# A vision-transformer block on one core: queries, keys and values from fp16 halves, and GpSimd's all-reduce ahead of the second norm's roots

## The chip, the cores and the metric

One core of one Trainium2 chip runs the whole program in one launch. The metric is the device time of an execution in microseconds. Before the change three runs gave 1093.47, 1098.73 and 1099.78, so the median is 1098.73. The core has a matrix engine (PE, its weight loads shown as PEld), a vector engine (DVE), a scalar engine (ACT), GpSimd (POOL), and SyncE (SP), which here only issues DMAs. They work on their own queues of instructions and meet at semaphores.

## The reference, cut to what matters

```python
h = einsum('bhid,oi,od->bho', x, weighted_sum, weight)     # 8 x 512 tokens of 256, from (8, 512, 256, 4)
h = concatenate([cls_tok, h], axis=1)                      # 513 tokens a sequence
h = h + attention(layernorm(h))
h = h + moe(layernorm(h))                                  # 8 experts, top 2, SiLU gate

def attention(x):                                          # over the 16 HEADS of one token, not over tokens
    q, k, v = (x @ w_qkv.T + b_qkv).reshape(B, N, 3, 16, 16)
    p = softmax(einsum('bnhd,bngd->bnhg', q, k) / 16)
    out = einsum('bnhg,bngd->bnhd', p, v)                  # then transposed, reshaped, times w_out, plus b_out
```

## The kernel before, in words

The program has three stages: attention with the routing (`attend_stage`, up to about 620 us), the experts (`expert_stage`), and the sum of the expert rows with h (`combine_stage`). The change lies in the first alone.

**Steps.** Tokens go in tiles of 128, two tiles to a pair. Pair 0 is the class token's tile (CLS) alone, pairs 1 to 16 hold the others. Every engine's program is one loop over i from -1 to LAST+1 = 18, which I call steps. In step i an engine does for pair i the attention proper, for pair i+1 (`early`) the queries, keys and values, for pair i+2 (`ahead`) the token matmuls and the first norm, for pair i-3 (`atts`) the output projection and the residual, and for pair i-4 (`z2s`) the second norm and the router. Steps 1 to 16 are full ones. The order in each queue is written out by hand.

**PE in a full step**: `transpose_z1` of both tiles of the next pair (L693) through one bank, so that the second waits for ACT's copy of the first (`copy_z1t`, L579); `logits` in four groups (L706 with kst, qst), each of which needs DVE's maxima (`largest`, L959) of the group before last in the program's order: the wait is `max_done`; between them `queries` (L758), `keys` (L767), `tokens` (L785), `transpose_z2` (L671) and `turn_max` (L724, waits for all eight maxima). Then `make_v` (L775), tokens, `route` (L810), and `keyed` (L706 with qst, kst) in four groups of two exponentials each, with `values` (L750) and the output projection (L797) between them. A group of `keyed` waits until the exponentials two groups back have read its banks.

**ACT**: copies of z1t, in odd steps `split_high` of one expert's weights (L620), the high fp16 half of queries and keys (`high`, L585), then eight exponentials (L596).

**DVE**: normalisation, maxima 0 and 1, `second_norm` (L1009), in odd steps `weight_scale` (L1086 to L1092), maxima 2 and 3, `low` (L950) for the queries, the other maxima, `low` for the keys, then the first norm's statistics and `layer_norm` (L945), in even steps `weight_size` (L1082), in odd steps `split_low` (L1096), then `copy_v` (L973), two `reorder` copies (L1078), and `residual` (L996 to L1000) for each of two tiles.

**GpSimd**: 1/sqrt for both norms by a power, `root` (L494, L496) and `root2` (L502, L504), the indirect scatters of routed rows (L513), and in the even steps 0 to 14 `weight_max` (L520): a partition all-reduce of the largest weight of an expert, which `weight_scale` of the next odd step waits for. In its queue it stands last in the step, behind both `root2`, which wait for the residual's statistics at the end of the step.

Of the kernel before, what the change touches and what calls it, by code (L numbers as in the profile page):

```python
# [15 lines left out]
NH, HD = 16, 16  # L16
# [190 lines left out]
def attend_stage(nc, banks, kept, x_t, cls, tok_w, tok_ws, w_qkv, b_qkv, w_o, b_o, w_router, w_gu, h, att_dram,  # L207
# [9 lines left out]
    with ExitStack() as ctx:  # L217
# [8 lines left out]
        wqk = sb("wqk", [P, KC, 2, 2, P])  # L226
        wv = sb("wv", [P, KC, C])
# [11 lines left out]
        mags = sb("mags", [P, 2, 3, 2])  # L239
        qk_scale = sb("qk_scale", [P, 4, 2])  # L240
# [6 lines left out]
        z1t = sb("z1t", [P, KC, 2 * P])  # L247
# [66 lines left out]
        stats_done, eps_added, rstd_done, z1_done = sem("stats_done"), sem("eps_added"), sem("rstd_done"), sem("z1_done")  # L314
        z1t_done, z1t_copied = sem("z1t_done"), sem("z1t_copied")
# [172 lines left out]
        def _(pool):  # L488
# [33 lines left out]
            pool.memset(half[:, :], -0.5).then_inc(filled, 1)  # L522
            pool.memset(qs1[:, :, :], 0.0).then_inc(staged, 1)
# [16 lines left out]
            pool.tensor_copy(id16[:, :], id32[:, :]).then_inc(cast, 1)  # L540
# [17 lines left out]
        def _(act):  # L558
# [12 lines left out]

            def copy_z1t(g, tau):
                n = pair_of(g)[tau]
                act.wait_ge(z1t_done, nth(n) + 1)
                wait(act, v_done, 2 * g)
                src = Z1T_BANK[:, 0:KC * P].rearrange("p (c m) -> p c m", c=KC)
# [46 lines left out]
            act.wait_ge(masks_stored, 16 * 4)  # L623
            for i in range(-1, LAST + 2):
# [19 lines left out]
                if not full:  # L644
                    for n in ahead[1:2]:
                        copy_h(n)
                    for n in atts:
                        copy_attt(n)
                    for x in todo:
                        exponent(i, x)  # L650
                    for n in z2s:
                        row_copy(n)
                else:
                    for n in ahead[1:2]:
                        copy_h(n)
                    for b, x in enumerate(todo):
                        exponent(i, x)
                        if b in (5, 7):
                            for n in atts[b // 2 - 2:b // 2 - 1]:
                                copy_attt(n)  # L660
                    for n in z2s:
                        row_copy(n)

        @block.tensor
        def _(pe):
# [87 lines left out]
            def queries(g, c):  # L753
                if c == 0:
                    pe.wait_ge(z1t_copied, through(g))
                    wait(pe, v_copied, 2 * g)
                for k in range(KC):
                    last = pe.matmul(QV_BANK[:, c * 2 * P:(c + 1) * 2 * P], wqk[:, k, 0, c, :], z1t[:, k, :], start=k == 0, stop=k == KC - 1)  # L758
                if c == 1:
                    last.then_inc(q_done, 1)  # L760

            def keys(g, c, y_before, rl_before):
                if c == 0:
                    wait(pe, h2_done, y_before)
                    wait(pe, rl_read, rl_before)
                for k in range(KC):
                    last = pe.matmul(KY_BANK[:, c * 2 * P:(c + 1) * 2 * P], wqk[:, k, 1, c, :], z1t[:, k, :], start=k == 0, stop=k == KC - 1)  # L767
                if c == 1:
                    last.then_inc(k_done, 1)

            def make_v(g, v):
                pe.wait_ge(q_split, 2 * g + 2)
                wait(pe, v_copied, 2 * g + v)
                for k in range(KC):
                    last = pe.matmul(QV_BANK[:, v * C:(v + 1) * C], z1t[:, k, v * P:(v + 1) * P], wv[:, k, :], start=k == 0, stop=k == KC - 1)  # L775
# [51 lines left out]
            pe.wait_ge(consts, 16)  # L827
            pe.wait_ge(qk_ready, 1)
# [97 lines left out]
        def _(dve):  # L926
# [13 lines left out]
            def layer_norm(n):  # L940
# [3 lines left out]
                wait(dve, z1t_done, u - 1)  # L944
                dve.tensor_scalar(z1[:, s, :], h[:, n, :], mv[:, s, 0:1], rstd[:, s, 1:2], ALU.subtract, ALU.mult).then_inc(z1_done, 1)  # L945

# [23 lines left out]
            def copy_v(g, v):  # L970
                dve.wait_ge(v_done, 2 * g + v + 1)
                wait(dve, v_stored, 16 * 2 * g)
                dve.tensor_tensor(vs[:, v, :], QV_BANK[:, v * C:(v + 1) * C], bv[:, :], ALU.add).then_inc(v_copied, 1)  # L973
# [135 lines left out]
            for k in range(KC):  # L1109
                dve.tensor_reduce(mags[:, 0, k, :], raw[:, k, 0:2 * C].rearrange("p (t c) -> p t c", t=2), AX.X, ALU.max,  # L1110
                                  apply_absolute_value=True).then_inc(mags_done, 1)
            dve.tensor_reduce(mags[:, 0, 2, :], bqk[:, :, :], AX.X, ALU.max, apply_absolute_value=True).then_inc(mags_done, 1)
            for k in range(KC):
                dve.tensor_copy(wv[:, k, :].rearrange("p (g d) -> p g d", g=NH), raw[:, k, 2 * C:].rearrange("p (d g) -> p g d", g=NH))
# [6 lines left out]
            chain.link(dve.tensor_scalar(inv, size, 2.0 / QS, 2.0 ** -9, ALU.mult, ALU.max))  # L1121
            chain.link(dve.reciprocal(up, inv))
            dve.scalar_tensor_tensor(att_scale[:, :], inv[:, 0:1], SCALE, inv[:, 1:2], ALU.mult, ALU.mult)
            for t in range(2):
                for k in range(KC):
                    for c in range(2):
                        dve.tensor_scalar(wqk[:, k, t, c, :].rearrange("p (d h) -> p d h", d=HD),
                                          raw[:, k, t * C:(t + 1) * C].rearrange("p (h c d) -> p c d h", c=2, d=HD)[:, c, :, :],
                                          up[:, t:t + 1], None, ALU.mult)
                last = dve.tensor_scalar(bqk[:, t, :], bqk[:, t, :], up[:, t:t + 1], None, ALU.mult)  # L1130
            last.then_inc(qk_ready, 1)
            layer_norm(CLS)
            dve.wait_ge(tok_in, 16 * 2)
# [5 lines left out]
            for i in range(-1, LAST + 2):  # L1139
# [53 lines left out]
                if not full:  # L1193
                    for n in atts:
                        residual(n)
                if early:
                    if i == -1:
                        dve.wait_ge(masks_stored, 16 * 4)
                    reorder(i + 1, qs1, q_stacked, qst, q_ordered)
                if early:  # L1200
                    reorder(i + 1, ks1, k_stacked, kst, k_ordered)
                if full:
# [331 lines left out]
```

## Time and profile before

| | before |
|---|---|
| median of 3 runs | 1098.73 us |
| profiled execution, its own time | 1098.9 us |
| span of its trace | 1096.6 us |
| PE / PEld busy | 81% / 67% |
| DVE / ACT / POOL busy | 49% / 33% / 19% |
| granted TensorE clock, mean of the span | 0.895 |

The span runs from the first to the last instruction; 2.3 us of the execution's time lie around it. Busy time of PE is modelled at its ends, so the distance from one start to the next tells what a matmul costs. A granted clock of 1.00 is 2.4 GHz, 0.50 is 1.2 GHz. The step from one first `transpose_z1` to the next takes 29.9 to 31.6 us for the full even steps from 4 on, and 37.1 to 38.1 us for the odd steps 5 to 13.

### The profile page before, as it was taken

The page shows a single profiled execution, that of the slowest core. Times are in us where ns is not written, and L with a number is a line of the kernel's source. Part 1 is how long each engine was busy: PE and PEld are TensorE (multiplying, and loading weights), DVE is VectorE, ACT ScalarE, POOL GpSimd, SP SyncE. Part 2 cuts the span into 40 slices and gives each one's busy share as a digit, 9 for nine tenths or more (in the row PEclk, how much of TensorE's full clock was granted, in tenths as well). Part 3 has the DMA queues.
Part 4 walks back from the last instruction along what each step waited for, and adds up shares of the span by engine and source line. Part 5 has one row for each costly group of instructions (what it writes and reads, how often), then busy time and mean ns, then how long its engine had stood idle before and what let it go on. Part 6 is the DMA issues. An engine that isn't in the chain of part 4 may idle for free. (4 is left out here: it accounts for less than half of the span.)

```text
span 1096.6 us, 20838 instructions
## 1 busy us (share of the span) xinstructions
PE 893.1 (81%) x6430; PEld 733.5 (67%) x6431; DVE 533.9 (49%) x1285; ACT 366.0 (33%) x695; POOL 207.0 (19%) x303
## 2 busy tenths in 40 slices
PE   0889998998989989899667532999999999999920
PEld 0667776786767767678456222888888888888810
DVE  5377765766757667576642340333332333333326
ACT  0123334333343333433322111444444444444410
POOL 2010010130411304013030421122222222222210
PEclk9889999998999989999776555999999999999965
DMA  5445463544635446343321026641111111111029
GB/s 165 125 111 167 108 181 82 138 134 112 198 80 143 127 111 197 81 133 99 78 89 48 30 76 240 260 179 59 59 58 48 58 49 54 58 56 58 13 100 361
DMA packets 143542, 123.97 MB, mean 113 GB/s; under 512 B 82968, under 2 KB 118079, under 8 KB 140272
## 3 DMA queue, kind: packets, MB, share of 16 engines
q1 hardware_dynamic: 132256, 101.97, 32.0%
q0 software_dynamic: 6976, 16.89, 4.3%
q10 hardware_dynamic: 4240, 4.20, 1.1%
q8 instruction: 41, 0.67, 0.3%
q14 instruction: 29, 0.24, 0.1%
HBM read 68.72 MB, written 42.58 MB: 101 GB/s over the span
## 5 line engine op out<-in xcount | busy, mean ns | idle before, releaser
L1373 DVE SCALAR_TENSOR_TENSOR hid<-bank,bu,sg 128x256 f32<-128x256 f32 x160 | 77.4, 484 | 217.8 <-ACT sg L1331 217.8
L1395 PE MATMUL bank<-zt,gu 128*128 128x256 f16 x640 | 175.5, 274 | 3.1 <-DMA down<-in_w_down 3.1
L1396 PE MATMUL bank<-zt,gu 128*128 128x256 f16 x640 | 175.5, 274 | 0.0
L1397 PE MATMUL bank<-zt,gu 128*128 128x256 f16 x640 | 175.4, 274 | 0.0
L1406 PE MATMUL bank<-down,hid 128*128 x640 | 159.9, 383 | 0.0
L1331 ACT ACTIVATE sg<-bank,bg,inv_scale 128x256 f32<-128x256 f32 x160 | 90.2, 564 | 179.0 <-PE bank L1397 150.7
L750 PE MATMUL bank<-vb,prob 128*128 128x96 f32 x1026 | 137.8, 285 | 0.5 <-ACT prob L596 0.5
L1310 POOL DMA_INDIRECT expert_out<-yw,zg x80 | 78.8, 985 | 309.7 <-ACT yw L1339 297.5
L750 PEld LDWEIGHTS bank<-vb,prob 128*128 128x128 f32 x1026 | 129.8, 199 | 7.0 <-issue 1.4
L785 PE MATMUL bank<-wtok,xs 128*128 128x256 f32 x512 | 134.3, 406 | 0.0
L1406 PEld LDWEIGHTS bank<-down,hid 128*128 128x128 f32 x640 | 112.2, 190 | 11.3
L785 PEld LDWEIGHTS bank<-wtok,xs 128*128 128x128 f32 x512 | 99.2, 203 | 14.9 <-issue 0.6
L959 DVE TENSOR_REDUCE nmx<-bank 128x4 f32<-128x512 f32 (+1 forms) x129 | 82.7, 682 | 28.8 <-PE bank L706 28.4
L596 ACT ACTIVATE prob<-bank,att_scale 128x512 f32<-128x512 f32 (+1 forms) x129 | 81.3, 681 | 37.3 <-PE bank L706 37.1
L513 POOL DMA_INDIRECT routed<-zx,slot x66 | 66.2, 1003 | 41.8 <-issue 22.9
L1396 PEld LDWEIGHTS bank<-zt,gu 128*128 x640 | 63.0, 98 | 15.2
L1395 PEld LDWEIGHTS bank<-zt,gu 128*128 x640 | 63.0, 98 | 13.6 <-issue 4.9
L1397 PEld LDWEIGHTS bank<-zt,gu 128*128 x640 | 63.0, 98 | 7.6
L1363 DVE SCALAR_TENSOR_TENSOR ye<-bank,inv_scale,bd 128x256 f32<-128x256 f32 x80 | 35.0, 480 | 62.2 <-PE bank L1406 62.2
L706 PE MATMUL bank<-kst,qst 56*128 56x128 f16 x513 | 28.9, 239 | 41.5 <-DVE nmx L959 34.6
L706 PEld LDWEIGHTS bank<-kst,qst 56*128 56x128 f16 x513 | 16.4, 102 | 63.0 <-DVE nmx L959 41.8
L1346 ACT ACTIVATE zt<-bank 128x1024 f16<-128x1024 f16 x40 | 40.9, 1023 | 50.2 <-PE bank L1428 50.2
(164 smaller groups left out, 1088.6 us busy)
## 6 DMA issues: line engine op xcount, KB each, us to landing
xs<-in_x_t SPq DMA_DIRECT2D x32, 512.0 KB, 7.5
zg<-routed SPq DMA_DIRECT2D x40, 258.0 KB, 2.7
gu_in<-in_w_gu SPq DMA_DIRECT2D x8, 1024.0 KB, 7.3
gu_halves<-gu SPq DMA_DIRECT2D x8, 1024.0 KB, 5.3
gu<-gu_halves SPq DMA_DIRECT2D x8, 1024.0 KB, 5.6
eo<-expert_out SPq DMA_DIRECT2D x8, 1024.0 KB, 14.1
qs<-hl SPq DMA_DIRECT2D x102, 64.0 KB
ks<-hl SPq DMA_DIRECT2D x102, 64.0 KB
```

The lines of the kernel that those rows point to most:

```text
L513: pool.indirect_dma_start(out=routed[:, :], out_offset=bass.IndirectOffsetOnAxis(ap=slot[0:r, g % 2, t, k:k + 1], axis=0), in_=zx[0:r, s0 ...
L596: act.activation(prob[:, x % PR, :, :].rearrange("p j m -> p (j m)")[:, 0:cols], L_BANK[x % 2][:, 0:cols], ACT.Exp, scale=att_scale[:, :]) ...
L750: last = pe.matmul(dst, prob[:, x % PR, j, :], pair, start=True, stop=True)
L785: last = pe.matmul(H_BANK[:, 0:C], xs[:, n % XR, c * P:(c + 1) * P], wtok[:, c, :], start=c == 0, stop=c == XC - 1)
L959: dve.tensor_reduce(nmx[:, at_:at_ + blocks], L_BANK[x % 2][:, 0:blocks * P].rearrange("p (j m) -> p j m", j=blocks), AX.X, ALU.max, negat ...
L1310: pool.indirect_dma_start(out=expert_out[:, :], out_offset=bass.IndirectOffsetOnAxis(ap=zg[:, s, t, ROW - 1:ROW].bitcast(U32), axis=0), in ...
L1331: act.activation(sg[:, c, :], GU_BANK[c][:, 0:TR], ACT.Silu, scale=inv_scale[:, bass.ds(e, 1)], bias=bg[:, bass.ds(e * MC + c, 1)]).then_i ...
L1373: dve.scalar_tensor_tensor(hid[:, s % 2, c, :], GU_BANK[c][:, TR:2 * TR], bu[:, bass.ds(e * MC + c, 1)], sg[:, c, :], ALU.add, ALU.mult).t ...
L1395: pe.matmul(dst, hi, z_hi, start=k == 0, stop=False)
L1396: pe.matmul(dst, hi, z_lo, start=False, stop=False)
L1397: last = pe.matmul(dst, lo, z_hi, start=False, stop=k == KC - 1)
L1406: last = pe.matmul(Y_BANK[t][:, 0:C], hid[:, s % 2, c, t * P:(t + 1) * P], down[:, bass.ds(e * (MC * C) + c * C, C)], start=c == 0, stop=c ...
```

## The change

Three things, all in `attend_stage`.

1. The normalised tile z1 is split into two fp16 halves, z1h (high, made on ACT, `z1_halves`) and the rest (made on DVE, `z1_rest`). PE transposes four fp16 blocks of a tile in place of two fp32 ones, and `copy_z1t` copies 512 fp16 numbers a partition in place of 256 fp32 ones. `z1_halves` stands behind the second and the fourth exponential of a full step, `z1_rest` behind each of the two `reorder`.
2. The weights of queries, keys and values are split into two fp16 halves before the loop; every product with them becomes three fp16 matmuls (high by high, high by low, low by high) in place of one fp32 one. The value weights get a scale of their own, taken out again in `copy_v`.
3. GpSimd's `weight_max` stands ahead of the two `root2` of its step; its cast of the identity to fp16 moves ahead of the two memsets of its start.

```diff
+            pool.wait_ge(consts, 16)
+            pool.tensor_copy(id16[:, :], id32[:, :]).then_inc(cast, 1)
             pool.memset(qs1[:, :, :], 0.0).then_inc(staged, 1)
...
+                if i >= 0 and i % 2 == 0 and (e := i // 2) < E:
+                    weight_max(e)
                 for n in att_tiles(i):
                     root2(n)
-                if i >= 0 and i % 2 == 0 and (e := i // 2) < E:
-                    weight_max(e)
...
+            def z1_halves(n):
+                u = nth(n)
+                act.wait_ge(z1_done, u + 1)
+                wait(act, z1t_done, u - 1)
+                act.activation(z1h[:, u % 2, 0:C], z1[:, u % 2, :], ACT.Copy).then_inc(z1_high, 1)
...
+            z1_halves(CLS)
...
                     for b, x in enumerate(todo):
                         exponent(i, x)
+                        if b in (1, 3):
+                            for n in ahead[b // 2:b // 2 + 1]:
+                                z1_halves(n)
...
-                pe.wait_ge(z1_done, u + 1)
+                pe.wait_ge(z1_low, u + 1)
...
-                for c in range(KC):
-                    last = pe.transpose(Z1T_BANK[:, c * P:(c + 1) * P], z1[:, u % 2, c * P:(c + 1) * P], id32[:, :])
+                for c in range(2 * KC):
+                    last = pe.transpose(Z1T_BANK[:, 0:KC * P].bitcast(F16)[:, c * P:(c + 1) * P], z1h[:, u % 2, c * P:(c + 1) * P], id16[:, :])
...
-                    last = pe.matmul(QV_BANK[:, c * 2 * P:(c + 1) * 2 * P], wqk[:, k, 0, c, :], z1t[:, k, :], start=k == 0, stop=k == KC - 1)
+                    dst = QV_BANK[:, c * 2 * P:(c + 1) * 2 * P]
+                    pe.matmul(dst, wqk[:, k, 0, 0, c, :], z1t[:, k, :], start=k == 0, stop=False)
+                    pe.matmul(dst, wqk[:, k, 0, 0, c, :], z1t[:, KC + k, :], start=False, stop=False)
+                    last = pe.matmul(dst, wqk[:, k, 0, 1, c, :], z1t[:, k, :], start=False, stop=k == KC - 1)
...
+            def z1_rest(n):
+                u = nth(n)
+                dve.wait_ge(z1_high, u + 1)
+                dve.tensor_tensor(z1h[:, u % 2, C:2 * C], z1[:, u % 2, :], z1h[:, u % 2, 0:C], ALU.subtract).then_inc(z1_low, 1)
...
             for t in range(2):
                 for k in range(KC):
...
                     for c in range(2):
-                        dve.tensor_scalar(wqk[:, k, t, c, :].rearrange("p (d h) -> p d h", d=HD),
...
+                        chain.link(dve.tensor_scalar(ordered[:, c, :, :], src[:, c, :, :], up[:, t:t + 1], None, ALU.mult))
...
+                    chain.link(dve.tensor_copy(wqk[:, k, t, 0, :, :], full_))
+                    chain.link(dve.tensor_tensor(wqk[:, k, t, 1, :, :], full_, wqk[:, k, t, 0, :, :], ALU.subtract))
...
+            for k in range(KC):
+                chain.link(dve.tensor_scalar(worder[:, :].rearrange("p (g d) -> p g d", g=NH), raw[:, k, 2 * C:].rearrange("p (d g) -> p g d", g=NH),
+                                             up[:, 2:3], None, ALU.mult))
+                chain.link(dve.tensor_copy(wv[:, k, 0, :], worder[:, :]))
+                chain.link(dve.tensor_tensor(wv[:, k, 1, :], worder[:, :], wv[:, k, 0, :], ALU.subtract))
+            dve.tensor_copy(mags[:, 0, 0, 0:1], inv_v[:, :]).then_inc(qk_ready, 1)
             layer_norm(CLS)
+            z1_rest(CLS)
```

Keys and values are changed as the queries are.

## Rows read from the trace of the kernel before

**Rows 1.** Stretches: step 9, step 12, part of step 16 (from:to, length, busy, PEclk).
```profile
315.50:353.10 37.60, 31.56 (x226) 24.98 (x224) 24.97 (x75) 13.34 (x26) 3.83 (x10) 0.91 0.44 117
422.60:452.70 30.10, 28.86 (x216) 23.26 (x217) 20.99 (x42) 11.33 (x24) 10.86 (x15) 1.00 0.52 155
559.00:590.00 31.00, 22.37 (x131) 18.44 (x131) 8.72 (x20) 7.56 (x15) 8.91 (x10) 0.51 0.10 35
```

**Rows 2.** Waits, 60 to 560 us: who waited for whom, total, times, longest.
```profile
DVE h L996 <- PE bank L797: 46.6, 21, 3.3
PE bank L706 <- DVE nmx L959: 28.5, 10, 4.3
DVE gmax L1086 <- POOL gmax L520: 24.4, 6, 4.5
```

**Rows 3.** Timeline of step 9: start, us, engine, line, operation, [idle before].
```profile
315.46 0.38 PE L693 MATMUL bank<-id,z 128*128 128x128 f32 x2
323.15 0.38 POOL L520 PARTITION_ALL_REDUCE gmax<-gmax  x1 [6.29 <-issue]
323.56 0.15 DVE L1086 TENSOR_SCALAR gmax<-gmax 128x1 uint32<-128x1 uint32 x1 [4.45 <-POOL gmax L520]
325.87 0.61 PE L706 MATMUL bank<-kst,qst 56*128 56x128 f16 x8 [4.33 <-DVE nmx L959]
332.19 0.27 PE L724 MATMUL bank<-id,nmx 128*32 128x128 f32 x1
```

**Rows 4.** Timeline of step 3, PE and DVE.
```profile
119.61 0.38 PE L693 MATMUL bank<-id,z 128*128 128x128 f32 x2
122.53 0.14 DVE L1086 TENSOR_SCALAR gmax<-gmax 128x1 uint32<-128x1 uint32 x1
130.37 0.27 PE L724 MATMUL bank<-id,nmx 128*32 128x128 f32 x1 [0.41 <-DVE nmx L959]
```

**Rows 5.** Timeline of step 12, GpSimd.
```profile
441.16 0.57 POOL L496 TENSOR_TENSOR rstd<-rstd,half 128x1 f32<-128x1 f32 x1
449.97 0.22 POOL L502 TENSOR_SCALAR rstd<-mv 128x1 f32<-128x1 f32 x1 [8.24 <-DVE mv L1000]
```

**Rows 6.** Timeline of the start.
```profile
14.33 1.03 DVE L1127 TENSOR_SCALAR wqk<-gu_in,qk_scale 128x128 f32<-128x128 f32 x4
20.34 0.25 POOL L494 TENSOR_SCALAR rstd<-mv 128x1 f32<-128x1 f32 x1 [7.24 <-issue]
25.66 3.75 PE L758 MATMUL bank<-z1t,wqk 128*128 128x256 f32 x8 [2.20 <-ACT z1t L579]
```

**Rows 7.** Timeline of step 12, PE.
```profile
423.61 0.41 PE L693 MATMUL bank<-id,z 128*128 128x128 f32 x2 [0.56 <-ACT z1t L579]
424.49 1.99 PE L758 MATMUL bank<-z1t,wqk 128*128 128x256 f32 x8
426.42 0.40 PE L706 MATMUL bank<-kst,qst 56*128 56x128 f16 x8
432.79 0.27 PE L724 MATMUL bank<-id,nmx 128*32 128x128 f32 x1 [0.23 <-DVE nmx L959]
```

**Rows 8.** Timeline of the expert stage, PE at full clock.
```profile
809.47 0.27 PE L1397 MATMUL bank<-zt,gu 128*128 128x256 f16 x1
809.58 0.27 PE L1395 MATMUL bank<-zt,gu 128*128 128x256 f16 x1
```

**Rows 9.** Groups of instructions, 60 to 570 us: busy us, mean ns of one.
```profile
L609 ACT ACTIVATE zx<-zx 128x512 f16<-128x512 f16 x24 | 13.7, 620 | 0.0
L579 ACT ACTIVATE z1t<-bank 128x256 f32<-128x256 f32 x30 | 11.5, 383 | 41.9 <-PE bank L693 41.9
L604 ACT ACTIVATE zx<-z 128x256 f16<-128x256 f32 x26 | 9.4, 420 | 5.5 <-DVE z L1009 5.5
L1015 DVE SCALAR_TENSOR_TENSOR zx<-z,zx 128x256 f16<-128x256 f32 x26 | 9.8, 417 | 0.0
```

**Rows 10.** Timeline of step 9, its second half, ACT, DVE and PE.
```profile
340.92 1.26 ACT L596 ACTIVATE prob<-bank,att_scale 128x512 f32<-128x512 f32 x2 [0.49 <-PE bank L706]
344.25 0.41 DVE L945 TENSOR_SCALAR z<-h,mv,rstd 128x256 f32<-128x256 f32 x1 [1.00 <-POOL rstd L496]
345.63 0.40 PE L706 MATMUL bank<-qst,kst 58*128 58x128 f16 x8
```

More of the change, by code:

```diff
@@ L246, in attend_stage @@
         z1 = sb("z1", [P, 2, C])
[L247 removed]
+        z1h = sb("z1h", [P, 2, 2 * C], F16)
+        z1t = sb("z1t", [P, 2 * KC, 2 * P], F16)
         hl = sb("hl", [P, 2, 2, 2, 2 * P], F16)
@@ L644, in _ @@
                 if not full:
+                    for n in ahead[0:1]:
+                        z1_halves(n)
                     for n in ahead[1:2]:
                         copy_h(n)
+                        z1_halves(n)
                     for n in atts:
@@ L657, in _ @@
                         exponent(i, x)
+                        if b in (1, 3):
+                            for n in ahead[b // 2:b // 2 + 1]:
+                                z1_halves(n)
                         if b in (5, 7):
@@ L766, in keys @@
                 for k in range(KC):
-                    last = pe.matmul(KY_BANK[:, c * 2 * P:(c + 1) * 2 * P], wqk[:, k, 1, c, :], z1t[:, k, :], start=k == 0, stop=k == KC - 1)
+                    dst = KY_BANK[:, c * 2 * P:(c + 1) * 2 * P]
+                    pe.matmul(dst, wqk[:, k, 1, 0, c, :], z1t[:, k, :], start=k == 0, stop=False)
+                    pe.matmul(dst, wqk[:, k, 1, 0, c, :], z1t[:, KC + k, :], start=False, stop=False)
+                    last = pe.matmul(dst, wqk[:, k, 1, 1, c, :], z1t[:, k, :], start=False, stop=k == KC - 1)
                 if c == 1:
@@ L774, in make_v @@
                 for k in range(KC):
-                    last = pe.matmul(QV_BANK[:, v * C:(v + 1) * C], z1t[:, k, v * P:(v + 1) * P], wv[:, k, :], start=k == 0, stop=k == KC - 1)
+                    dst, high_ = QV_BANK[:, v * C:(v + 1) * C], z1t[:, k, v * P:(v + 1) * P]
+                    pe.matmul(dst, high_, wv[:, k, 0, :], start=k == 0, stop=False)
+                    pe.matmul(dst, high_, wv[:, k, 1, :], start=False, stop=False)
+                    last = pe.matmul(dst, z1t[:, KC + k, v * P:(v + 1) * P], wv[:, k, 0, :], start=False, stop=k == KC - 1)
                 last.then_inc(v_done, 1)
@@ L827, in _ @@
             pe.wait_ge(consts, 16)
+            pe.wait_ge(cast, 1)
             pe.wait_ge(qk_ready, 1)
@@ L972, in copy_v @@
                 wait(dve, v_stored, 16 * 2 * g)
-                dve.tensor_tensor(vs[:, v, :], QV_BANK[:, v * C:(v + 1) * C], bv[:, :], ALU.add).then_inc(v_copied, 1)
+                dve.scalar_tensor_tensor(vs[:, v, :], QV_BANK[:, v * C:(v + 1) * C], inv_v[:, :], bv[:, :], ALU.mult, ALU.add).then_inc(v_copied, 1)
             def normalize(g, tau):
@@ L1109, in _ @@
             for k in range(KC):
[L1110 removed]
+                dve.tensor_reduce(mags[:, 0, k, :], raw[:, k, :].rearrange("p (t c) -> p t c", t=3), AX.X, ALU.max,
                                   apply_absolute_value=True).then_inc(mags_done, 1)
[L1112 to L1114 removed]
+            dve.memset(mags[:, 0, 2, 2:3], 0.0)
+            dve.tensor_reduce(mags[:, 0, 2, 0:2], bqk[:, :, :], AX.X, ALU.max, apply_absolute_value=True).then_inc(mags_done, 1)
             dve.tensor_copy(bv[:, :].rearrange("p (g d) -> p g d", g=NH), raw_bv.rearrange("p (d g) -> p g d", g=NH)).then_inc(v_ready, 1)
@@ L1120, in _ @@
             chain.link(dve.tensor_scalar(size.bitcast(U32), bound.bitcast(U32), 0x7F800000, None, ALU.bitwise_and))
-            chain.link(dve.tensor_scalar(inv, size, 2.0 / QS, 2.0 ** -9, ALU.mult, ALU.max))
+            chain.link(dve.tensor_scalar(inv[:, 0:2], size[:, 0:2], 2.0 / QS, 2.0 ** -9, ALU.mult, ALU.max))
+            chain.link(dve.tensor_scalar(inv[:, 2:3], size[:, 2:3], 2.0 / QS, 2.0 ** -60, ALU.mult, ALU.max))
             chain.link(dve.reciprocal(up, inv))
+            dve.tensor_copy(inv_v[:, :], inv[:, 2:3])
             dve.scalar_tensor_tensor(att_scale[:, :], inv[:, 0:1], SCALE, inv[:, 1:2], ALU.mult, ALU.mult)
@@ L1193, in _ @@
                 if not full:
+                    for n in ahead:
+                        z1_rest(n)
                     for n in atts:
@@ L1199, in _ @@
                     reorder(i + 1, qs1, q_stacked, qst, q_ordered)
+                if full:
+                    for n in ahead[0:1]:
+                        z1_rest(n)
                 if early:
                     reorder(i + 1, ks1, k_stacked, kst, k_ordered)
+                if full:
+                    for n in ahead[1:2]:
+                        z1_rest(n)
                 if full:
```

24 lines of the change are left out of this document (13 added, 11 removed).

## The prediction

> **What bounds the kernel now.** I read the page first, then the stretches between one `transpose_z1` and the next, then the waits, then the timelines of single steps. PE is the busiest engine, and a step in which nothing goes wrong shows what that means: step 12 has 28.9 us of PE work in 30.1 us at full clock [rows 1]. The odd step 9 has the same work to do and takes 37.6 us. What it has more is a hole: DVE stands 4.45 us in front of `weight_scale` until GpSimd's all-reduce is done, the maxima are queued behind it, and PE's third group of logits stands 4.33 us for them [rows 3]. The all-reduce itself takes 0.38 us; ahead of it lie 6.29 us in which GpSimd waits for nothing that the profile shows, though the value it reduces was ready long before. That is preparation which begins only when the instruction's turn comes, and its turn comes behind the two `root2` at the end of the step. Six steps have this wait, 24.4 us in all, and PE's waits for maxima add up to 28.5 us [rows 2]. They are the odd steps 5 to 15: up to step 2 there is no `root2`, so in step 3 DVE reaches L1086 with no wait [rows 4]. Behind each hole the granted clock falls to 0.50 for a while (mean 0.91 over step 9) [rows 1].
>
> So the even steps are PE's, the odd ones GpSimd's, DVE's and then PE's.
>
> **The products.** A fp32 product of 256 columns is two PE instructions here: four products of `queries` stand as x8, from 424.49 to the next start at 426.42, 1.93 us [rows 7]. A fp16 matmul of 256 columns comes every 0.11 us [rows 8]. Twelve of them take 1.31 us; with the 0.2 us that the queries' 1.93 hold over eight even intervals of 0.216, 1.51. So queries and keys save 0.42 us each, and each `make_v` (half as much work) 0.22. Four fp16 transposes for two fp32 ones I cost at nothing: PE's part is small against the wait for ACT there.
>
> **The chain at the step's start.** Transpose, copy, transpose, copy, queries is a chain through one bank. The copy is 383 ns now; the nearest row for 512 fp16 numbers is 620 ns, read from SBUF; between 383 and 620, I take 0.60, so two copies add 0.43 us, of which nothing is covered: PE already waits 0.56 us for the first copy [rows 7, 9]. In an even step this eats the saving of the queries. The keys' 0.42 and the first `make_v`'s 0.22 stay. The second `make_v` stands between two groups of `keyed` with a wait for the exponentials behind it, so its saving becomes wait. Even step: -0.6 us (bounds 0 and -1.5), six of them from 4 to 14: -3.8.
>
> **The new work on ACT and DVE.** `z1_halves` is like L604, 420 ns, and `z1_rest` like L1015, 417 ns [rows 9]. On DVE 0.84 us a step stand ahead of the residual, which waits for PE anyway (46.6 us in all) [rows 2]: covered. On ACT the first stands in a hole of 0.49 us that the exponentials have [rows 10]: covered. The second must wait for z1 of the step's second tile. In even steps it is ready in time. In odd ones it is not: the fourth exponential ends at 342.18 and z1 at 344.66 [rows 10], because `split_low` and the routing stand ahead of `layer_norm` on DVE. Behind this wait stand exponentials 5 to 8. They start at 345.1 in place of 343.2, the pair ends at 346.3, and PE's last `keyed`, which started at 345.63 and needs them, starts 0.7 us later. Odd step, second half: +0.7 - 0.2 = +0.5.
>
> **The swap, first half of odd steps.** With the maximum ready in time, step 9 should look like step 3, where the turn of the maxima came 10.76 us after the first transpose [rows 4]; plus 0.73 for the second norm, which step 3 has not, plus 0.21 for one longer copy ahead of the first logits: 11.7. DVE and ACT (`weight_scale`, `split_high`, `high`, `low`, maxima, in a row) pace this half, so the faster products give nothing in it. But the all-reduce now stands ahead of the roots. In step 12 the last `root` ends at 441.73; 6.3 later the all-reduce runs, to 448.4. Does GpSimd need as much to come back to ordinary instructions? The only row that shows it is the start: 7.24 us without a shown wait between the first all-reduce and the first root [rows 6]. Then the `root2` that could start at 449.97 [rows 5] starts at 455.6, the second ends at 457.4, and step 13, begun at 452.5, has its second norm 1.3 us late: 13.0. Bounds: no return at all gives 11.7, 7.24 gives 13.0; forward loads of the same kind took 6.3 [rows 3], which would give 0.1 to 0.4 late, and the row of the start fell while DMAs were dense, so I take the middle, 12.35. Step 9 has 332.19 - 315.46 = 16.73 [rows 3]; its wait is 0.38 longer than the mean of the six (24.4/6), so 16.35. The gain is 4.0 in the first half, 3.5 for the step, six times: -21 (at the bounds -17 and -25).
>
> The Trainium skill (GPSIMD Engine Reference, 2.1 Instruction dispatch) says that the first call of a freshly loaded GpSimd kernel pays a load of its code of about 6 us (5.95 measured there), unseen in the profile. With that figure for the way back as well, the second norm would hardly be late and the sum would come to about 1076. The trace agrees on the way in (5.8 to 6.3 us in eight cases) and has 7.24 for the one return it shows.
>
> **The clock.** Holes of some 2 and 1.4 us remain in the odd steps (PE waits for maxima 2 and 3, then 4 and 5). The clock may fall there as it does now; in step 9 that cost 0.8 of the 16.7 us, since DVE was late anyway. The wait at the start of every step grows. I add 2.5 us (0 to 8).
>
> **The start.** Ahead of the loop DVE gets 4 x (2 scalings of 0.26 [rows 6], a cast, a subtraction) and 2 x (scaling, cast, subtraction) in place of 8 scalings and 2 copies, with a wait behind each link: 9 us of work against 4. DVE had 4.75 us idle until the first root, so half is covered. GpSimd's identity cast waits for its DMA, and the two memsets, which ran at once, end 4 us later, which delays the preparation of its first all-reduce by 2. z1 of CLS is then done near 25.8 in place of 22.6; ACT's table load of 1.3, half and rest, and longer copies follow: first queries at 29.9, not 25.66 [rows 6]. Products at half clock save twice as much (0.9 us for the queries), and the rests ahead of the reorders in steps -1 and 0 add 1 us each. Together +3.5 (2 to 6). Steps 1 to 3: nothing.
>
> **The sum.** +3.5 - 3.8 - 21 + 2.5 = -18.8 on the profiled 1098.9: 1080. The median of the runs, 1098.73, is the same within 0.2.
>
> **Rivals.** (a) *A wait in place of the one removed*: GpSimd's return takes longer than 7.24, or the held exponentials cost more than 0.7. Every microsecond of return beyond 7.24 costs one in each odd step, and near 10.6 nothing is left of the swap. At 9.2 with the start at +6: 1098.9 + 6 - 3.8 - 9 + 2.5 = 1094. For it: both stand ahead of the critical second norm and exponentials. Against: forward loads never took more than 6.3. 0.17. (b) *More than the sum*: quick return, no falls of clock in the odd steps, and the last full step at full clock. There PE ran at 0.51 over 31 us [rows 1] and was busy throughout the last 15, worth 7.5 us. -2.5 - 4 - 7.5: 1066. 0.20. (c) *Slower, by the clock*: the longer chain at the step's start, with PE waiting twice for ACT's copies, leaves each full step with one more stretch at 1.2 GHz. The stretches behind today's holes are 6.8 us long, which loses 3.4 in an even step and about 2.6 in an odd one: 1080 + 36 = 1116. It decides from six such stretches on. For it: two even steps (8 and 10) had a short one right behind this chain. Against: 4, 6, 12 and 14 had none. 0.07. The Trainium skill (TensorE: Matmul & The Clock Gate, HAM oscillation) says that waits between bursts of matmuls bring the engine back to its low clock; the trace agrees behind each of the six holes. (d) That three fp16 matmuls cost more than one fp32 product is excluded by the x8 [rows 7] and the interval [rows 8].
>
> **The numbers.** The forecast has 0.56 (1072 to 1089 of its own), (a) 0.17, (b) 0.20, (c) 0.07. What can be told from no change here is about 1%, 11 us, so faster is below 1087.8: 0.76; the same 0.17; slower 0.07. The range takes the forecast, most of (a) and (b): 1064 to 1095.
>
> **What would show it.** Right: no wait at `weight_scale`; `turn_max` near 12.3 us behind the first transpose in odd steps; a gap of 6 to 7 us on GpSimd behind each all-reduce; x12 fp16 in 1.5 us; a wait of about 2 us of ACT ahead of the second `z1_halves` in odd steps and 0.7 of PE; even steps at 29.4; first queries near 30 us. Wrong: a second norm that waits over 2 us for `root2`, or even steps with a clock below 1.00.

## The result, and the profile after

Twenty runs of the changed kernel have their median at 1090.58 us (1084.67 to 1096.88), twenty of the kernel before at 1099.83. The ratio is 0.9914, with a 95% interval from 0.9892 to 0.9935: faster by 9 us, where I had forecast 19. The sign and the range held, but the gain is just under half of the forecast. By the line that the prediction itself drew at 1% (1087.8 us), the changed kernel is among what can't be told from no change, which had a chance of 0.17. So the forecast was wrong. In short: the odd steps 5 to 13 gained what was forecast; the start lost 8 us in place of 3.5, and step 1, which had been put at nothing, lost 6.

The profiled execution took 1094.13 us, span 1091.9, so it lies 3.5 above its own median, and against the profiled 1098.9 of before the two traces can explain 4.8 us of the 9. From the page, its totals and its clock line:

```profile
PE 872.0 (80%) x6700; PEld 716.7 (66%) x6701; DVE 554.0 (51%) x1334; ACT 383.9 (35%) x728; POOL 208.3 (19%) x303
...
PEclk9877999999999999999766555999999999999975
```

Nothing in the totals tells what happened; steps do. The starts of the steps (first transpose to first transpose, step 16 by its first logits) in both traces, rounded to 0.1 us, so that a difference can be off by 0.1:

| | start before | start after | after - before | its change over the step |
|---|---|---|---|---|
| first transpose of all | 22.8 | 31.0 | +8.2 | |
| step 1 | 62.7 | 70.7 | +8.0 | **+6.0** |
| step 2 | 93.7 | 107.7 | +14.0 | +0.5 over steps 2 and 3 |
| step 4 | 149.7 | 164.2 | +14.5 | -0.5 |
| step 5 | 179.5 | 193.5 | +14.0 | -3.0 |
| step 9 | 315.5 | 323.8 | +8.3 | -3.9 |
| step 10 | 353.1 | 357.5 | +4.4 | -0.6 |
| step 15 | 520.7 | 517.5 | -3.2 | +0.1 |
| step 16 | 557.1 | 554.0 | -3.1 | -1.2 to its last `values` |

The odd steps 5 to 13 gained 18.5 us (3.0, 3.1, 3.9, 4.3, 4.2), as forecast. The even steps 6 to 14 lost 1.3 together, where about 3 were to be gained. And 14 us had been lost before step 2 began, where I had put 3.5.

Stretches of the trace after (from:to, length, busy with counts, PEclk, DMA share, GB/s): step 1 in three parts and whole, then steps 4, 9 and 10, and the end of step 15.

```profile
70.70:80.00 9.30, 6.21 (x48) 4.10 (x48) 7.45 (x14) 3.69 (x5) 0.38 (x1) 0.63 0.55 155
80.00:93.40 13.40, 11.27 (x84) 8.24 (x82) 10.11 (x20) 3.57 (x9) 1.65 (x4) 1.00 0.30 70
93.40:107.10 13.70, 13.70 (x75) 12.97 (x75) 4.32 (x5) 3.93 (x7) 0.00 (x0) 0.50 0.79 260
70.70:107.70 37.00, 31.78 (x208) 25.91 (x208) 22.30 (x39) 11.19 (x19) 2.03 (x5) 0.72 0.54 161
164.20:193.50 29.30, 27.33 (x234) 22.26 (x234) 21.44 (x43) 12.37 (x26) 2.74 (x7) 1.00 0.40 120
323.80:357.50 33.70, 28.06 (x241) 22.57 (x240) 25.81 (x77) 14.49 (x28) 4.34 (x11) 1.00 0.50 132
357.50:388.40 30.90, 28.85 (x232) 22.87 (x233) 21.50 (x44) 12.45 (x26) 10.44 (x14) 0.94 0.48 148
536.70:554.00 17.30, 16.71 (x116) 14.71 (x115) 8.80 (x17) 6.49 (x12) 0.79 (x2) 0.70 0.48 126
```

Step 9 has no fall of the clock left (1.00; 0.91 in [rows 1]), and step 4 ran in 29.3 us as forecast. Step 10 has 0.94: 3.4 us at 1.2 GHz. Step 1 has one stretch of 13.7 us in which PE was busy from end to end and the granted clock was 0.50, that is 1.2 GHz. The same stretch of step 1 before is this:

```profile
72.00:85.40 13.40, 12.61 (x81) 9.41 (x80) 9.94 (x20) 3.63 (x9) 1.65 (x4) 1.00 0.30 69
85.40:93.70 8.30, 8.30 (x87) 7.86 (x82) 5.28 (x6) 3.79 (x6) 0.00 (x0) 1.00 0.50 124
```

The same products took 8.3 us at full clock: that is where 5.4 of step 1's 6 us went. What PE did ahead of the fall, timeline of after, and then of before:

```profile
91.05 0.40 PE L724 MATMUL bank<-qst,kst 58*128 58x128 f16 x8 [1.12 <-DMA qst<-mxs]
92.80 0.40 PE L724 MATMUL bank<-qst,kst 58*128 58x128 f16 x8 [0.59 <-ACT prob L607]
93.13 3.54 PE L768 MATMUL bank<-vb,prob 128*128 128x96 f32 x16
```

```profile
83.37 0.40 PE L706 MATMUL bank<-qst,kst 58*128 58x128 f16 x8
...
85.12 0.40 PE L706 MATMUL bank<-qst,kst 58*128 58x128 f16 x8 [0.29 <-ACT prob L596]
```

Two waits of `keyed`, 1.12 us for the reorder's DMA and 0.59 for ACT's exponentials, and then the low clock. Before, PE came straight from the token matmuls to the first of the two (they end at 83.29), and the second wait was 0.29 long. With the faster products PE gets to `keyed` 19.2 us behind the step's first transpose (91.05 - 1.12 - 70.73), before 20.7 (83.37 - 62.66), and it waits there instead.

The first half of step 9, which answers to [rows 3]:

```profile
318.45 0.38 POOL L524 PARTITION_ALL_REDUCE gmax<-gmax  x1 [5.87 <-issue]
...
323.85 0.39 PE L711 MATMUL bank<-id,z1h 128*128 128x128 f16 x4
324.27 0.60 ACT L590 ACTIVATE z1t<-bank 128x512 f16<-128x512 f16 x1 [1.81 <-PE bank L711]
325.01 0.38 PE L711 MATMUL bank<-id,z1h 128*128 128x128 f16 x4 [0.78 <-ACT z1t L590]
325.88 0.25 POOL L506 TENSOR_SCALAR rstd<-mv 128x1 f32<-128x1 f32 x1 [7.05 <-issue]
326.08 0.28 PE L777 MATMUL bank<-z1t,wqk 128*128 128x256 f16 x1 [0.36 <-ACT z1t L590]
327.50 0.40 PE L724 MATMUL bank<-kst,qst 56*128 56x128 f16 x8
327.83 0.41 DVE L1042 TENSOR_SCALAR z<-h,mv,rstd 128x256 f32<-128x256 f32 x1 [0.47 <-POOL rstd L508]
328.16 0.15 DVE L1119 TENSOR_SCALAR gmax<-gmax 128x1 uint32<-128x1 uint32 x1
336.00 0.27 PE L742 MATMUL bank<-id,nmx 128*32 128x128 f32 x1 [0.23 <-DVE nmx L992]
348.45 0.42 ACT L581 ACTIVATE z1h<-z 128x256 f16<-128x256 f32 x1 [1.98 <-DVE z L973]
```

The all-reduce now runs 5.4 us ahead of the step, `weight_scale` (L1119) waits for nothing, GpSimd comes back to ordinary instructions only 7.05 us later, and `turn_max` (L742) comes 12.15 us behind the first transpose. Twelve fp16 products take 1.42 us (326.08 to 327.50).

The waits of after between 60 and 560 us (total, times, longest) count both legs of that switch:

```profile
POOL gmax L524 <- issue: 47.5, 8, 6.1
POOL rstd L506 <- issue: 42.8, 6, 7.7
PE bank L724 <- DVE nmx L992: 24.7, 15, 3.3
DVE z L1042 <- POOL rstd L508: 3.9, 8, 0.7
```

On the way in 5.9 us a time, on the way back 42.8 over six times, 7.1.

### The profile page after: what moved, and what is told of

The parts are those of the page before. It is cut to its first block and busy times, and to the rows that moved or that the text cites. A ratio compares the mean times of both kernels' runs of the same rounds, so it can differ in the third digit from the quotient of the medians.

```text
span 1091.9 us, 21491 instructions
## 1 busy us (share of the span) xinstructions
PE 872.0 (80%) x6700; PEld 716.7 (66%) x6701; DVE 554.0 (51%) x1334; ACT 383.9 (35%) x728; POOL 208.3 (19%) x303
## 3 DMA queue, kind: packets, MB, share of 16 engines
q1 hardware_dynamic: 132256, 101.97, 31.2%
## 5 line engine op out<-in xcount | busy, mean ns | idle before, releaser
L768 PE MATMUL bank<-vb,prob 128*128 128x96 f32 x1026 | 145.8, 296 | 2.5 <-ACT prob L607 2.5
L768 PEld LDWEIGHTS bank<-vb,prob 128*128 128x128 f32 x1026 | 137.5, 210 | 9.1 <-issue 3.8
L812 PE MATMUL bank<-wtok,xs 128*128 128x256 f32 x512 | 125.8, 386 | 0.0
L812 PEld LDWEIGHTS bank<-wtok,xs 128*128 128x128 f32 x512 | 92.2, 191 | 14.2 <-issue 2.6
L1446 PEld LDWEIGHTS bank<-zt,gu 128*128 x640 | 62.8, 98 | 13.7 <-issue 5.2
L498 POOL TENSOR_SCALAR rstd<-mv 128x1 f32<-128x1 f32 x33 | 7.6, 231 | 245.2 <-DVE mv L966 238.0
L711 PE MATMUL bank<-id,z1h 128*128 128x128 f16 x132 | 13.4, 226 | 49.1 <-DVE z1h L978 33.6
```

Of the source, the lines that this page charges most:

```text
L768: last = pe.matmul(dst, prob[:, x % PR, j, :], pair, start=True, stop=True)
L812: last = pe.matmul(H_BANK[:, 0:C], xs[:, n % XR, c * P:(c + 1) * P], wtok[:, c, :], start=c == 0, stop=c == XC - 1)
L1446: pe.matmul(dst, hi, z_hi, start=k == 0, stop=False)
```

## The experiments

Each was measured beside the kernel before, whose median in the same session is given with it. Stretches and timelines are of one execution each. Where a diff has "...", lines are left out.

**1. The swap alone, and the halves alone.** First `before` with nothing but the two calls exchanged, and then the changed kernel with them exchanged back:

```diff
+                if i >= 0 and i % 2 == 0 and (e := i // 2) < E:
+                    weight_max(e)
                 for n in att_tiles(i):
                     root2(n)
-                if i >= 0 and i % 2 == 0 and (e := i // 2) < E:
-                    weight_max(e)
```

> The kernel before with GpSimd's maximum ahead of the second roots, and nothing else. Theory (the swap is worth what the sum said, the halves gave it back): the six waits at weight_scale go, turn_max of the odd steps stands 12 to 12.7 us behind the first transpose in place of 16.3, the start is unchanged, even steps stay at 29.9: 1099.8 - 6 x 3.6 = 1078. Rival (the swap itself is worth only what the whole change gave, since the clock or the late second norm takes the rest): 1088 to 1092.

Measured: 1080.01 against 1101.8, ratio 0.9811 (0.9755 to 0.9867). The swap is worth 21 us by itself.

```profile
305.70:339.00 33.30, 29.25 (x226) 23.49 (x224) 25.04 (x75) 13.34 (x26) 4.23 (x11) 1.00 0.49 132
339.00:368.90 29.90, 28.66 (x216) 23.20 (x216) 20.92 (x42) 11.33 (x24) 10.45 (x14) 1.00 0.53 156
```

These are steps 9 and 10 of the swap alone: 33.3 us with fp32 products and 29.9. Both are shorter than in the changed kernel (33.7 and 30.9).

> The changed kernel with GpSimd's order of before, so the fp16 halves alone. Theory: the halves cost more at the start (8 us) than they save in the steps, so slower than before: 1102 to 1108, odd steps with the old wait of 4 us and first queries near 33 us. Rival (halves harmless, the swap weak): 1095 to 1100.

Measured: 1108.12 against 1101.8, ratio 1.0064 (1.003 to 1.0098). This is the whole change without the swap, so the identity's cast is still ahead at the start. The fp16 halves with it are slower than what they replace, by 7 us. Steps 1 and 9 of it:

```profile
70.60:107.30 36.70, 31.49 (x207) 25.60 (x205) 22.19 (x39) 11.21 (x19) 2.04 (x5) 0.72 0.54 162
329.40:367.60 38.20, 30.36 (x242) 24.28 (x241) 25.80 (x77) 14.45 (x28) 3.84 (x10) 0.91 0.44 118
```

The 36.7 of step 1 come with the halves, whatever GpSimd's order: the swap alone has 31.1 there. By their ratios the two parts are -20.8 and +7.0, together -13.8; the changed kernel itself shows -9.5. The 4.3 us between lie within the intervals of the three, and I read nothing from them.

**2. The start.** The cast of the identity goes behind the class token's root; then also the value weights' split goes behind `wtok`'s, and ACT loads its table on a dummy copy:

```diff
-            pool.wait_ge(consts, 16)
-            pool.tensor_copy(id16[:, :], id32[:, :]).then_inc(cast, 1)
...
             root(CLS)
+            pool.wait_ge(consts, 16)
+            pool.tensor_copy(id16[:, :], id32[:, :]).then_inc(cast, 1)
```

> The changed kernel with the cast of the identity behind the first root in place of ahead of the two memsets. Theory: the first all-reduce, at 17.2 us in the changed kernel, falls back to about 13.1, the first queries from 32.8 to about 28.8, and the time by 3 to 4 us: 1087. Rival (the start is DVE's work, not GpSimd's order): no more than 1 us.

> As the run before, and the split of the value weights behind the token weights, and ACT's table loaded ahead of its first waits by a dummy copy. Theory: first queries another 3.5 us earlier, near 25.5 as before the change, and 7 us in all off the changed kernel: 1083 to 1084. Rival (the start's delay is taken up later by waits for DMA or x tiles): under 3 us in all.

Measured: 1087.01 for the cast (0.9857, 0.9803 to 0.9911) and 1084.79 for all three (0.9856, 0.9813 to 0.9899), beside 1101.8 of before. The start of the changed kernel, and then those of the two experiments, timelines:

```profile
17.20 0.42 POOL L532 PARTITION_ALL_REDUCE mags<-mags  x1 [8.60 <-issue]
24.79 0.44 POOL L498 TENSOR_SCALAR rstd<-mv 128x1 f32<-128x1 f32 x1 [7.17 <-issue]
28.68 1.28 ACT L581 ACT_TABLE_LOAD   x1 [28.54 <-DVE z L973]
32.84 0.37 PE L777 MATMUL bank<-z1t,wqk 128*128 128x256 f16 x1 [1.27 <-ACT z1t L590]
```

```profile
14.47 0.43 POOL L530 PARTITION_ALL_REDUCE mags<-mags  x1 [10.20 <-DVE mags L1146]
21.87 0.25 POOL L498 TENSOR_SCALAR rstd<-mv 128x1 f32<-128x1 f32 x1 [6.96 <-issue]
30.12 0.37 PE L777 MATMUL bank<-z1t,wqk 128*128 128x256 f16 x1 [1.27 <-ACT z1t L590]
```

```profile
14.17 0.43 POOL L531 PARTITION_ALL_REDUCE mags<-mags  x1 [9.89 <-DVE mags L1149]
27.18 0.37 PE L780 MATMUL bank<-z1t,wqk 128*128 128x256 f16 x1 [1.27 <-ACT z1t L591]
```

With the cast put back the first queries come 2.7 us earlier (32.84 to 30.12), with the value weights' split and the table load another 2.9. These are differences of single executions, and the start varies: the five other kernels that keep the cast ahead have their first queries at 31.2 to 33.6. I had expected the all-reduce at 13.1 and the queries at 28.8 and then near 25.5, and all three came later, though the times were near what I had expected (1087, and 1083 to 1084). In the first of the two GpSimd no longer paces the all-reduce: it waits for DVE's maxima, whose DMA landed 1.3 us later than in the changed kernel (DVE starts at 12.45, not 11.18). By the ratios both kernels lie 6 us under the changed one and at the same place, though their queries differ by 2.9 us; the intervals are 12 and 9 us wide, so the medians don't confirm the two shares. Step 1 stays at 36.8 and 37.0 us: an earlier start does not mend it.

**3. Both transposes of a pair in one bank.** The second tile's four blocks go to the other half of the bank, so that PE no longer waits 0.78 us for ACT's copy of the first, and both copies stand behind both transposes:

```diff
+        def place(n):
+            return 0 if n == CLS or n % 2 == 0 else 2 * KC * P
...
-                act.wait_ge(z1t_done, nth(n) + 1)
+                act.wait_ge(z1t_done, nth(pair_of(g)[-1]) + 1)
...
-                wait(pe, z1t_copied, u)
+                wait(pe, z1t_copied, u if n == CLS or n % 2 == 0 else u - 1)
...
```

> The changed kernel with the second tile's transposes in the other half of the same bank, made right behind the first tile's, and both copies behind both. Theory (the chain at the step's start costs its length and, in even steps, falls of the clock): queries start 1.8 us behind the first transpose in place of 2.24, even steps go from 30.8 (29.2 without a fall) to 28.7 with no fall behind the chain, odd steps gain under 0.4 since DVE and the roots pace them: 7 to 10 us off the changed kernel, 1082 to 1084. Rival (falls of the clock have another cause): the chain's 0.45 alone, 3 to 5 us off.

Measured: 1083.45 against 1098.31, ratio 0.9856 (0.9822 to 0.989). Step 6 of it, 30.8 us in the changed kernel:

```profile
225.20:254.00 28.80, 27.13 (x232) 22.18 (x233) 21.36 (x44) 12.26 (x26) 10.64 (x14) 1.00 0.53 161
```

None of the even steps 2 to 14 has a fall of the clock in this trace (an odd one, step 5, has). In step 6, 0.4 us are the shorter chain (29.2 to 28.8) and 1.6 the clock. The falls don't come in a fixed number, though. The changed kernel's trace has one in each of the even steps 6 to 14; five other kernels with the same chain and the fp16 halves have them in two (three kernels) or four (two kernels) of these five steps, the kernel before (8 and 10) and the swap alone (12 and 14) in two; and the third kernel of experiment 6, where both transposes stand ahead of both copies, still has them in steps 10 and 14 (30.3 and 30.5 us). So the profiled execution of the changed kernel had as many as there can be, which fits its place 3.5 us above its own median. That the second transpose runs while ACT copies the first was not tried, as both would be in one bank at once.

**4. The second `z1_halves` later**, behind the sixth exponential in place of the fourth:

```diff
-                        if b in (1, 3):
+                        if b == 1:
...
+                        if b == 5:
+                            for n in ahead[1:2]:
+                                z1_halves(n)
```

> The changed kernel with the second z1_halves of a full step behind the sixth exponential in place of the fourth, so that no exponential is queued behind its wait for z1. Theory: the wait of PE for the exponentials in odd steps falls from 1.2 us to 0.6, six times: 3 to 4 us off the changed kernel, 1088. Rival (the held exponentials were covered): within 1 us.

Measured: 1088.45 against 1098.31, ratio 0.9893 (0.9863 to 0.9923). That is 2 us below the changed kernel, less than either interval is wide: not told apart from nothing. In the trace its odd steps are about as long as the changed kernel's (33.0 to 34.0, one with a fall 35.8), and the time from `turn_max` to the next step, over steps 5 to 13, is 21.3 us in the mean against 21.5. So ACT's wait of 1.98 us for z1 cost PE little in the first place, where I had expected 3 to 4 us in all.

**5. Is it the clock?** These experiments take no dependence away. They put matmuls that nobody reads into PE's queue, so that PE works while it would wait: fifteen around the first `keyed` of step 1, or seven between the two transposes and three ahead of the queries in each full step. The edit of the first:

```diff
+            def fill(count, at_):
+                for _ in range(count):
+                    pe.matmul(QV_BANK[:, at_:at_ + C], wqk[:, 0, 0, 0, 0, :], wv[:, 0, 0, :], start=True, stop=True)
...
+                    if i == 1:
+                        wait(pe, q_split, 2 * (i + 1) + 2)
+                        wait(pe, v_copied, 2 * (i + 1) + 1)
+                        fill(10, C)
                     keyed(i, 0)
+                    if i == 1:
+                        fill(5, C)
```

> The changed kernel with 15 more fp16 matmuls in step 1 alone, whose results are overwritten: 10 ahead of the first keyed products, where PE waits 1.1 us for a DMA, 5 behind them, where it waits 0.6 us for ACT. They lengthen nothing. Theory (in step 1 the clock falls behind these waits and stays low over all the value products, which costs 5.8 us): step 1 falls from 36.9 to about 31 us, and the time by 5 to 6. Rival (the low clock there comes from the value products or is chance): no change.

> The changed kernel with 7 more fp16 matmuls between the two tiles' transposes of each full step and 3 ahead of the queries, where PE waits 0.78 and 0.36 us for ACT's copies; their results are overwritten. Theory (the longer, emptier chain makes the clock fall in even steps, 1.6 us each): no stretches of 3.4 us at low clock behind the chain, even steps 29.2 in place of 30.8, 4 to 8 us off the changed kernel. Rival (the falls have another cause): no change, falls at the same places.

Measured: 1084.39 (0.986, 0.9828 to 0.9892) and 1083.34 (0.9848, 0.9813 to 0.9882), both against 1098.31. Step 1 of the first, its last part and whole:

```profile
92.60:100.70 8.10, 8.10 (x80) 7.70 (x81) 5.23 (x7) 4.10 (x7) 0.00 (x0) 1.00 0.62 167
...
69.90:100.70 30.80, 26.82 (x222) 21.19 (x222) 22.28 (x39) 11.21 (x19) 2.04 (x5) 0.89 0.46 121
```

Steps 6 and 10 of the second:

```profile
224.10:253.30 29.20, 28.36 (x242) 22.96 (x243) 21.41 (x44) 12.38 (x26) 10.59 (x14) 1.00 0.49 152
...
351.40:380.60 29.20, 28.35 (x241) 22.96 (x242) 21.45 (x44) 12.40 (x26) 10.47 (x14) 1.00 0.50 155
```

With added work and no dependence taken away, step 1 goes from 37.0 to 30.8 us and the even steps 6 to 14 from 30.8 to 29.2. What went with it is the granted clock. For step 1 this rests on every trace: seven kernels with the halves and nothing filled in there take 36.5 to 37.0 us, the three that are filled 30.5 to 30.8. For the even steps it rests on one trace without a fall in them, where unfilled kernels have two to five; and step 9 of that trace, filled as well, has a fall that it had not in the changed kernel. The even steps' own work was as short as forecast (29.4); it was the clock that took the gain.

**6. What lies beyond.** The swap alone with the bank of experiment 3 (fp32 transposes); then all the mendings of the halves together (start, bank, hold, filling in step 1); then that with 60 such matmuls in step 16 too; and the swap with the bank and the same filling (120 matmuls of half the columns). The filling of step 16, its first two places:

```diff
                 logits_of(0)
+                if i == NG - 1:
+                    wait(pe, v_copied, 2 * NG)
+                    fill(24, 0)
...
                 logits_of(1)
+                if i == NG - 1:
+                    fill(8, 0)
...
```

> The kernel before, fp32 products kept, with the swap and with both tiles' transposes in one bank ahead of both copies. Theory: even steps lose the 0.56 us wait and the second copy's share, 29.9 to about 29.4; odd steps stay, since DVE paces them: 1077, 2 to 4 us under the swap alone. Rival: nothing over the swap alone, 1080.

> The changed kernel with all mends at once: start, both transposes ahead of both copies, the later z1_halves, and the 15 matmuls in step 1. Theory (the shares add up): 7 + 7 + 2 + 6 = 22 us off the changed kernel, 1069 to 1071, under the swap alone (1080). Rival (the mends share one cause and overlap): 1077 to 1080, no better than the swap alone.

> As the run before, and in the last full step (16) 60 fp16 matmuls with overwritten results in PE's waits for maxima, DMA and exponentials. Theory (the clock stays low for 27 to 31 us there only because PE came from waits): the stretch of low clock in step 16 goes or shrinks below 10 us, and 6 to 9 us of time with it: 1062 to 1064. Rival (the products of that step keep it low themselves): no change, or slower by the matmuls.

> The kernel before with the swap, one bank for both transposes and the same filling of step 16 (120 matmuls of 128 columns). Theory: as e7_swap_bank less 6 to 9 us, 1069 to 1071, which is 5 to 8 us over the mended halves; rival: the halves bring nothing even when mended, and this one is as fast as e12_all_last.

Measured, all against 1099.02:

| kernel | median us | ratio (95%) |
|---|---|---|
| swap and bank, fp32 | 1067.80 | 0.9742 (0.9698 to 0.9785) |
| halves, all mended | 1064.97 | 0.9688 (0.9654 to 0.9723) |
| halves, all mended, step 16 filled | **1060.43** | 0.9651 (0.9616 to 0.9686) |
| swap and bank, fp32, step 16 filled | 1063.26 | 0.9669 (0.9636 to 0.9702) |

The third beats both kernels of the case, by 39 us the one before and by 30 the changed one. Step 16 without and with the filling, from its first logits to its last `values`; the first fence is the second kernel of the table, the second the third:

```profile
527.30:564.20 36.90, 25.51 (x156) 21.01 (x155) 11.06 (x31) 8.37 (x16) 9.70 (x12) 0.58 0.09 30
```

```profile
525.00:552.40 27.40, 22.50 (x216) 18.25 (x215) 10.96 (x31) 8.31 (x16) 9.50 (x12) 1.00 0.12 41
```

Sixty more matmuls, and 9.5 us less in that stretch. In these two traces 0.9 us of it are given back behind step 16: from its first logits to the end of the span it takes 540.8 and 532.1 us. In the medians only 4.5 arrive, and the two intervals overlap a little; the profiled execution of the second kernel is the slowest of its six (1070.34), so 9.5 is more than a usual execution gains.

All four came out faster than I had expected: 1077, 1069 to 1071, 1062 to 1064, and 1069 to 1071. The first was the largest miss: it came to 1067.80. The ratios, 0.9742 and 0.9811, put it 7.6 us below the swap alone. Its even steps take 29.4 us with no fall, against 29.9 and two of 31.5 in the swap alone: 0.5 in six steps and 3.2 for the two falls, about 6. I had counted the chain and not the falls; the rest is inside the intervals. And the last two lines say what the halves are worth once their waits are mended: 3 us, where I had expected 5 to 8, with intervals that overlap. That is not told apart from nothing.

## Where the prediction was right, and why it was wrong

**The products**: right. Twelve in 1.42 us (1.51 forecast).

**The swap, first half of odd steps**: right. `turn_max` at 12.15 us (12.35), the wait at L1086 gone, 21 us for the swap alone against the -21 of six odd steps. Its one unknown, GpSimd's way back, is near its upper bound (7.1 in the mean, where I took the middle of 6.3 and 7.24) and cost less than I had put, since DVE waited 3.9 us in all for the second norm's roots. The Trainium skill (GPSIMD Engine Reference, 2.1 Instruction dispatch) has about 6 us for the first call of a freshly loaded kernel: the trace agrees on the way in (5.9 a time), and for the way back the measured 7.1 decides. Rival (a) fell in its mechanism, since the way back is 7.7 at most, not 9.2; its start at +6 was nearer than mine. Its sum was wrong too: at a return of 7.24 the swap had been costed at -17, so at 9.2 about -5 was left and not -9, and its time was 1098 and not 1094.

**The second half of odd steps**: right in size for step 9. From `turn_max` to the next step it takes 21.5 us (357.5 - 336.0), 20.9 before [rows 1, 3]: +0.6, forecast +0.5. The reason that I gave for it, exponentials held by `z1_halves`, is shown for less than half: experiment 4 takes that wait away and 0.2 us a step come back. In **step 15 it was wrong**: its first half gained 3.2, its second lost 3.3. There two waits of `keyed`, 1.94 us for the DMA and 0.59 for ACT, are followed by a mean clock of 0.70 from 536.7 to 554.0, as in step 1. With the swap alone the second of these waits is not there and the half takes 20.7 us as before the change; with the halves alone it takes 24.1. But the halves are not shown to be the cause: the two fp32 kernels of experiment 6 take 22.3 and 27.4 there, and the kernels with the halves 20.6 to 24.1, each with low clock in the step. I had multiplied step 9 by six, though step 15 makes no tokens for a later pair. That this leaves PE less to fill its waits with is my reading, which no run tests.

**The start**: the step "Together +3.5" failed; it was 8.0 at the start of step 1. The first queries came 7.2 later than before (32.84), not 4.2, and from there to step 1 another 0.9 was lost where I had 0.7 coming back. In that stretch the trace has 10.2 us at 0.50, the kernel before 6.8. The kernel with the cast put back has 6.8 too and takes 35.7 us over it, the one with the whole start mended 10.2 and 37.8, the changed one 37.9: this second part goes with one more fall, which the other kernels with the halves don't have. The first part is one delay. I had moved the first all-reduce by 2, to about 14.6. It ran at 17.20: the memsets that now follow the cast end at 8.60, and the preparation took 8.60 us behind them (7.3 to 9.7 in five other kernels with this start), where those of the steps took 5.9. DVE's part (17.66 to 28.17, 10.5 us) came out as costed (about 10.3, from the all-reduce's forecast end to z1's forecast start). With the cast put back the all-reduce ran at 14.47 and the queries came at 30.12: these 2.7 go with the cast, within the spread of the start given in experiment 2. The Trainium skill's 6 us of load, from the same section, would have given 14.6; the measured 8.60 decides. Why this preparation is longer I can't show: it falls among the dense DMAs of the start, and that is only a coincidence in time.

**"Steps 1 to 3: nothing"** failed, and is the largest error: +6.0 in step 1, a term put at nothing. Two waits at `keyed`, which the shorter products brought, were followed by 13.7 us at 1.2 GHz; with PE kept at work in those waits the step takes 30.8 us (experiment 5). I looked at the odd steps' holes and not at what shorter products do to PE's waits where nothing else bounds the step. Every kernel with the halves and no filling in step 1 has it, at 36.5 to 37.0 us; every other one takes 30.5 to 31.5.

**The clock** failed as a term: 2.5 us, put into the odd steps. The odd steps 5 to 13 have none (1.00), and the even ones have it, 3.4 us at 1.2 GHz in each of 6, 8, 10, 12 and 14, 1.6 us a step. This is the place of rival (c), right behind the longer chain of transposes and copies, at half the length that I gave it, and in the profiled execution it took what the products had saved in the even steps; the other kernels with this chain had it in two to four of the five and the kernel before in two, so its size there is in part that execution's luck, and that the longer chain brings more falls is likely but rests on these few traces. The prediction named "even steps with a clock below 1.00" as what would prove it wrong, and they did. The row that spoke for it, steps 8 and 10 of before with a short fall behind this very chain, was given 7 in 100; two of six steps already on the edge, and a change that lengthens exactly that chain by 0.43 us, deserved more. The Trainium skill (TensorE: Matmul & The Clock Gate, HAM oscillation) says that waits between bursts of matmuls bring the engine back to its low clock; experiment 5 agrees for step 1 and the even steps, where with the waits filled the falls are gone.

The sum against the profiled pair, measured less forecast: start +4.5, step 1 +6.0, steps 2 and 3 +0.5, even steps +4.6 (+0.8 for -3.8), step 15 +3.6, odd steps 5 to 13 -1.0, clock term -2.5 (counted in the steps here), last step and what follows -1.7. Together 14.0, and the two times differ by -4.8 in place of -18.8. The medians differ by 9.3, so about 4.5 of these 14 belong to the two profiled executions and not to the kernels.

## What to carry to other kernels

Count PE's waits and where they lie, not only their lengths: a product made faster ahead of a wait turns into a longer wait, and the clock behind it can take back more than the product saved, as in step 1 here. A change that comes back in every step is to be priced in the first, a middle and the last one, since they differ in what fills the holes. Where an engine has to switch between two kinds of instruction at a cost either way, put the switch where both ways are covered; here moving one call was worth 21 us, and the rest of the change cost 7. And where falls of the clock come and go between executions, read how often from several traces before you price one.

## What the runs showed of the hardware that I had not expected

The low clock does not always end when PE gets busy: in step 1 it stayed at 0.50 for 13.7 us over value products of fp32 with 96 columns, PE busy throughout, and in step 16 of the kernel before the mean was 0.57 over 35.5 us. And work that is thrown away can make a kernel faster: 15 matmuls of 0.11 us in step 1 took 6.2 us off it, 60 in step 16 took 9.5 off that stretch. GpSimd pays for an all-reduce twice, 5.9 us ahead of it and 7.1 behind it before the next ordinary instruction (means of eight and of six times).
